# Six 0/1 matmul groups as one block of four banks behind the keys, in a mixture-of-experts stage

## The edit

The six `put` of a slot no longer stand between the steps of the keys. They form one block (`put_block`) between `do_keys` and `x_T`. Groups 0 to 5 write banks 6, 7, 4, 5, 6, 7; banks 4 and 5 are those that the values of the same slot write next. So `do_values(s, v)` now waits for the adds of groups 2 and 3 rather than for `s_yl`, and in the block only groups 4 and 5 need adds of the same block. In the tail the groups write banks 6, 7, 0, 1, 2, 3. DVE's `y_add` reads the bank given to it; its order, that of ACT, POOL and SP, and all sizes are as before.

```
-            def do_keys(s, c, j, p, put_of=None):
+            def put_block(s, p):
+                for g in range(6):
+                    if g in (0, 1) and (not isinstance(s, int) or s >= 1):
+                        pe.wait_ge(s_add, 6 * s - 1 + g)
+                    if g >= 4:
+                        pe.wait_ge(s_add, 6 * s - 3 + g)
+                    put(s, g, p, put_banks[g])
+
+            def do_keys(s, c, j, p):
...
-                    if put_of is not None and 1 <= k <= 6:
-                        put(put_of, k - 1, p)
...
+                if ahead_of_put:
                     pe.wait_ge(s_yl, 2 * s + v - 1)
+                elif not isinstance(s, int) or s >= 1:
+                    pe.wait_ge(s_add, 6 * s - 3 + v)
...
-                do_keys(s + 1, 4 + 8 * p, j, 1 - p, None if isinstance(s, int) and s == 0 else s - 1)
+                do_keys(s + 1, 4 + 8 * p, j, 1 - p)
+                if not isinstance(s, int) or s >= 1:
+                    put_block(s - 1, 1 - p)
                 if x_ahead:
                     x_T(s + 2, p, 16 * j + 32)
...
-            do_values(2 * prev + 3, 12, prev + 1, 1, 0)
+            do_values(2 * prev + 3, 12, prev + 1, 1, 0, ahead_of_put=True)
+            pe.wait_ge(s_add, 12 * prev + 12)
             for g in range(6):
-                put(2 * prev + 2, g, 0)
-            do_values(2 * prev + 3, 12, prev + 1, 1, 1)
+                put(2 * prev + 2, g, 0, end_banks[g])
+            do_values(2 * prev + 3, 12, prev + 1, 1, 1, ahead_of_put=True)
             for g in range(6):
-                put(2 * prev + 3, g, 1)
+                pe.wait_ge(s_add, 12 * prev + 13 + g)
+                put(2 * prev + 3, g, 1, end_banks[g])
```

More of the change, by code:

```diff
@@ L509, in spent @@
             return (c - XRING) // 2 + 1
+        put_banks, end_banks = (6, 7, 4, 5, 6, 7), (6, 7, 0, 1, 2, 3)
         turn_banks, logit_banks = [(3, 7), (0, 1), (2, 3)], (4, 5, 4)
@@ L1126, in y_lo, with y_add @@
                 nc.vector.tensor_tensor(yl[:, v, :], ps[4 + v], yh[:, v, :].bitcast(F32), ALU.subtract).then_inc(s_yl, 1)
-            def y_add(s, g):
+            def y_add(s, g, bank):
                 dve.wait_ge(s_put, 6 * s + g + 1)
                 rows_of = acc[:, g % NT, g // NT * HALF:(g // NT + 1) * HALF]
-                nc.vector.tensor_tensor(rows_of, ps[6 + g % 2], rows_of, ALU.add).then_inc(s_add, 1)
+                nc.vector.tensor_tensor(rows_of, ps[bank], rows_of, ALU.add).then_inc(s_add, 1)
             def dve_slot(s, p, first=False, x_ahead=True):
@@ L1135, in dve_slot @@
                     for g in range(6):
-                        y_add(s - 1, g)
+                        y_add(s - 1, g, put_banks[g])
                 if x_ahead:
@@ L1155, in _ @@
             for g in range(6):
-                y_add(2 * prev + 2, g)
+                y_add(2 * prev + 2, g, end_banks[g])
             for v in range(2):
@@ L1159, in _ @@
             for g in range(6):
-                y_add(2 * prev + 3, g)
+                y_add(2 * prev + 3, g, end_banks[g])
         @block.tensor
@@ L1374, in two_experts, with put @@
                     last.then_inc(s_spent, 1)
-            def put(s, g, p):
+            def put(s, g, p, bank):
                 v, t = g // NT, g % NT
@@ L1382, in put @@
                     pe.wait_ge(s_yl, 2 * s + v + 1)
-                if not isinstance(s, int) or 6 * s + g >= 2:
-                    pe.wait_ge(s_add, 6 * s + g - 1)
                 to = place[p][:, t * P:(t + 1) * P]
-                nc.tensor.matmul(ps[6 + g % 2], to, yh[:, v, :], start=True, stop=False)
-                nc.tensor.matmul(ps[6 + g % 2], to, yl[:, v, :], start=False, stop=True).then_inc(s_put, 1)
-            def do_keys(s, c, j, p, put_of=None):
+                nc.tensor.matmul(ps[bank], to, yh[:, v, :], start=True, stop=False)
+                nc.tensor.matmul(ps[bank], to, yl[:, v, :], start=False, stop=True).then_inc(s_put, 1)
+            def put_block(s, p):
[6 more added lines that the diff above has]
+            def do_keys(s, c, j, p):
                 pe.wait_ge(s_xa, s + 1)
@@ L1397, in do_keys, with do_values @@
                     two_experts(c + 2 * (k // 4), j, ps[0], xgT[p], k, k % 4, k == 0, k == DC - 1)
-                    if put_of is not None and 1 <= k <= 6:
-                        put(put_of, k - 1, p)
-            def do_values(s, c, j, p, v):
+            def do_values(s, c, j, p, v, ahead_of_put=False):
                 if v == 0:
                     pe.wait_ge(s_he, s + 1)
-                if not isinstance(s, int) or s >= 1:
+                if ahead_of_put:
                     pe.wait_ge(s_yl, 2 * s + v - 1)
+                elif not isinstance(s, int) or s >= 1:
+                    pe.wait_ge(s_add, 6 * s - 3 + v)
                 for k in range(EF):
```

## What the kernel has to compute

```
xt = layernorm(x)                                  # 384 x 1024
gates = sigmoid(xt @ expert_sel.T)                 # 384 x 32
sel_val, sel_idx = top_k(gates, 4)                 # four experts a token
scores = relu(einsum('nd,edf->nef', xt, keys)) * gate_full[:, :, None]   # keys: 32 x 1024 x 512
out = einsum('nef,efv->nv', scores, values)        # values: 32 x 512 x 1024
x = x + out
```

## The kernel as it stood

| | us |
|---|---|
| median of 3 runs | 874.13 (871.21 to 874.85) |
| the profiled execution's own time | 872.25 |
| its span | 870.4 |
| PE busy | 846.5 (97%) |
| DVE busy | 413.4 (47%) |
| ACT busy | 237.4 (27%) |

### Profiler output for the unedited kernel

One profiled execution on the slowest core, in us unless ns is written; L12 is line 12 of the kernel. 1 busy time (PEld: TensorE's weight loads), 2 busy tenths in 40 slices (PEclk: granted clock), 3 DMA queues, 4 the chain that ended last, 5 costly groups with the idle time before them and its releaser, 6 DMA issues.

```text
span 870.4 us, 11821 instructions
## 1 busy us (share of the span) xinstructions
PE 846.5 (97%) x4126; PEld 534.6 (61%) x4126; DVE 413.4 (47%) x903; ACT 237.4 (27%) x406; POOL 193.2 (22%) x199
## 2 busy tenths in 40 slices
PE   6999999999999999999999899999999999999997
PEld 6987879988988999964578433333333333333332
DVE  7589947643444354468547613333333333333334
ACT  3454312332332332268721111111111111111110
POOL 2033344453444400068700210000000000000000
PEclk9999999999999999999999699999999999999999
DMA  9943432333434343300059699999999999999921
GB/s 348 402 166 145 161 131 97 97 107 136 137 107 146 130 167 121 121 0 1 2 231 413 235 364 424 425 427 424 427 425 427 426 427 425 427 424 427 424 107 73
DMA packets 37464, 219.84 MB, mean 253 GB/s; under 512 B 8064, under 2 KB 8448, under 8 KB 12592
## 3 DMA queue, kind: packets, MB, share of 16 engines
q1 hardware_dynamic: 29232, 203.44, 57.8%
q0 software_dynamic: 7328, 15.05, 4.8%
q10 hardware_dynamic: 864, 0.83, 0.3%
HBM read 218.01 MB, written 4.43 MB: 256 GB/s over the span
## 4 chain that ended last, share of the span: by engine, by line
PE 89%; DVE 6%; issue 1%; DMA 1%; ACT 1%; POOL 1%; DVEq 0%; ACTq 0%; POOLq 0%
PE ps L1372 31%; PE ps L1167 13%; PE ps L1169 13%; PE ps L1168 13%; PE ps L1386 5%; PE ps L1387 3%; PE ps L1415 2%; PE ps L458 2%; PE ps L434 1%; PE ps L447 1%; PE ps L1423 1%; POOL pr L424 1%; PE ps L1249 1%; DMA ei<-in_edges 1%; DVE wl L852 1%
## 5 line engine op out<-in xcount | busy, mean ns | idle before, releaser
L852 DVE TENSOR_TENSOR wl<-raw,wh 128x1024 fp32r<-128x1024 f32 x88 | 108.1, 1230 | 131.9 <-ACT wh L688 131.5
L688 ACT ACTIVATE wh<-raw 128x1024 fp32r<-128x1024 f32 x88 | 93.0, 1060 | 210.4 <-PE ps L1169 210.1
L1372 PE MATMUL ps<-ring,xgT 128*64 128x512 f32 x576 | 147.9, 609 | 0.2 <-ACT xgT L778 0.2
L622 POOL DMA_INDIRECT plane<-code,idx x96 | 98.0, 1021 | 118.6 <-DMA plane<-code,idx 91.9
L1131 DVE TENSOR_TENSOR acc<-ps,acc 128x512 f32<-128x512 f32 x108 | 74.1, 691 | 98.7 <-PE ps L1387 98.7
L1167 PE MATMUL ps<-xnh,wh 128*128 128x384 f32 x256 | 87.0, 340 | 0.9 <-DVE xnl L952 0.9
L1169 PE MATMUL ps<-xnh,wl 128*128 128x384 f32 x256 | 86.4, 338 | 0.0
L1168 PE MATMUL ps<-xnl,wh 128*128 128x384 f32 x256 | 86.4, 338 | 0.0
L1126 DVE TENSOR_TENSOR yl<-ps,yh 128x512 fp32r<-128x512 f32 x36 | 24.9, 691 | 117.4 <-ACT yh L796 117.4
L1386 PEld LDWEIGHTS ps<-yh,place 128*128 128x128 f32 x108 | 20.1, 186 | 84.1 <-DVE acc L1131 67.8
L1372 PEld LDWEIGHTS ps<-ring,xgT 128*64 128x64 f32 x576 | 32.6, 135 | 62.7 <-issue 62.3
(11 more groups left out here) (203 smaller groups left out, 1322.2 us busy)
## 6 DMA issues: line engine op xcount, KB each, us to landing
ring<-in_keys SPq DMA_DIRECT2D x72, 1024.0 KB, 12.8
raw<-in_values SPq DMA_DIRECT2D x36, 1024.0 KB, 12.3
ring<-in_values SPq DMA_DIRECT2D x36, 1024.0 KB, 12.7
raw<-in_w_v SPq DMA_DIRECT2D x8, 1024.0 KB, 4.8
raw<-in_w_q SPq DMA_DIRECT2D x8, 1024.0 KB, 4.8
raw<-in_w_k SPq DMA_DIRECT2D x8, 1024.0 KB, 4.8
key_rows<-key_dram POOLq DMA_DIRECT2D x6, 1024.0 KB, 5.9
raw<-in_w_mq SPq DMA_DIRECT2D x4, 1024.0 KB, 9.1
```

The source lines that it names most:

```text
L622: nc.gpsimd.indirect_dma_start(plane[m], bass.IndirectOffsetOnAxis(idx[:, g:g + 1].bitcast(U32), 0), code[:, g:g + 1], None, bounds_check= ...
L688: nc.scalar.activation(wh[:, s % SUB], raw[:, c % RAW, 2 * (s % 2):2 * (s % 2) + 2, :], ACT.Copy)\
L852: nc.vector.tensor_tensor(wl[:, s % SUB], raw[:, (s // 2) % RAW, 2 * (s % 2):2 * (s % 2) + 2, :], wh[:, s % SUB].bitcast(F32), ALU.subtrac ...
L1372: last = nc.tensor.matmul(to[half, :], what[:, k, half], ring[(c + side) % XRING][:, kc, :], start=first, stop=fin)
```

## Forecast, written ahead of the run

PE alone bounds the kernel; its 32.9 us saving would give a span of 837.5, but the last landing plus following work gives 848.0, 22.4 us less than 870.4, and a median of 851.7 us; range 846.5 to 859, forecast's chance 73%.

## Timing with the edit

Faster: a run takes 2.6% less time than it did.

The changed kernel takes 850.29 us (median of 4 runs, 848.82 to 850.51), the kernel before 873.72 us (median of 4 runs, one more than in the table above). The ratio is 0.9737, with a 95% interval of 0.9714 to 0.9759. The profiled execution has a span of 847.3 us and took 850.34. The forecast was 848.0 for the span and 851.7 for the median.

What follows compares the result with a forecast made beforehand.

Steps and rivals of the forecast that it cites:

- What bounds the kernel before: Whole run: PE alone sets the end; the DMA stream is next, its last chunks landing 24 us before use.
- The change of kind, 0.35 us: Keys with puts between steps: each put pays 0.35 us for going from 64-column to 128-column weights and back.
- The block at 2.8 us, no waits: Put block behind the keys: twelve matmuls of 0.23 us, 2.8 us, with no wait for DVE's adds.
- the sum had 1.97: Slots 1 to 15: puts cost 4.77 us, the block 2.80, so each slot saves 1.97 us of PE time.
- the upper bound that I set aside: Block price from the old two-bank tail, 4.30 us, leaving 0.47 us saved a slot; costlier-block rival, 13%.
- Where PE meets the stream: Late slots: PE catches up with the landing chunks four or five slots before the end; from there landings count.
- The sum with the landings: End of run: each last landing plus PE work that must follow; latest 847.8, plus 0.2, a span of 848.0 us.
- PE's own saving, 32.9 us: All slots and tail, for PE alone: 32.9 us saved, a span of 837.5, which the landings do not allow.
- get faster with more in flight: Rival for the weight stream: more queued makes it faster, PE keeps all its gain, 841.2 us; 6%.
- that rule: Trainium skill's clock rule: waits for the next weights throttled PE in every tile; by it the 1.2 GHz rival is the outcome.
- this rival: Last slots: new waits drop TensorE to 1.2 GHz and it ends slower, the 22.4 us gain gone; 4%.
- the 1.6 that the sum had for the tail: Tail: 1.17 us saved on slot 16's puts and 0.45 on DVE's adds behind slot 17's last values.

## Looking back

### Why the prediction was right

- **What bounds the kernel before.** PE alone: halved loads (1.0007) and a second gather (1.0003) both change nothing.
- **The change of kind, 0.35 us.** Right: 19.48 us a slot with three fewer.
- **The block at 2.8 us, no waits.** It took 2.89, and a slot saves 2.05 where the sum had 1.97; the 7.09 for keys without puts, taken from slot 0, is 6.97 in the later slots. Four banks are needed for it: on two it took 4.25, close to the upper bound that I set aside.
- **Where PE meets the stream.** I wrote of four or five slots before the end and of waits from about slot 12; the first wait is in slot 10, seven slots before the end. The saving of a slot was 0.08 too small, and I projected the last landings back at an even pace. It did not touch the end, which hangs on the last landings alone.
- **The sum with the landings.** The step that decided. The first pair of the last values at 829.8 + 18.0 = 847.8; measured 829.4 and a span of 847.3, 17.9 behind it. It is a near tie, as it was in the sum: slot 17's keys stood there with 815.1 + 32.2 = 847.3, the trace has their landing at 814.87, and PE came from them to the first pair only 0.4 us before that was complete. No run tells the two landings apart. The median comes out 1.4 us below the forecast; half of that is the span's 0.7. The rest is scatter of the runs: the profiled run before lay 1.9 us below its median and this one on it, while 1.2 us more lie around its span.
- **PE's own saving, 32.9 us.** The halved loads show 34.2 by the spans and 34.6 from slot 1's keys to the last add; 11.1 to 11.5 of it are lost to the stream ("some 10 us").
- **The rivals.** The stream did not get faster with more in flight: 426 GB/s still, though 26/2.44, some 11 chunks, were queued instead of five. So the 435 GB/s of the Trainium skill, "DMA: Bandwidth & Descriptors", section "Where 436 GB/s comes from", did not come as a free gain. PE's clock stayed at 1.00 in every stretch behind 560 us, in spite of the waits; the longest wait that a matmul shows is 1.29 us. The kernel that the Trainium skill tells of in "TensorE: Matmul & The Clock Gate", section "HAM oscillation — how this bites in real kernels", waited 3 to 5 us each time. The prediction expected some 2 us a slot here, in up to four pieces, and yet let that rule stand for this kernel; the lengths differ. With the second gathers the clock did fall once, behind waits of 0.19 and 1.74 us, so that this rival stayed away here by a margin that no run measured.

### What to carry to other kernels

Two full resources are rarely equal: look for who waits, and read the last landings against the moment they are used. The smallest of these distances, with what is saved behind the last use, is about the most that a faster engine can gain: here 21.0 us for the first pair of the last values, and the 1.6 that the sum had for the tail. Sum each last landing with the work that must follow it, and take the latest: here it gave the span to 0.7 us. And group matmuls by the shape of their weights; but the banks decide whether a group is cheap.

### What the runs showed of the hardware

SP's issues of keys in the changed kernel, ns at least, in the median and at most:

```profile
L535 SPq DMA_DIRECT2D ring<-in_keys x56: 332/1964/5966, 527.1 to 788.6; - x56
```

With some 11 chunks of 1 MB in flight, estimated from 26/2.44, SP's issue of one more took 1.96 us, where it took 0.33 before. That fits an SP that is held until there is room, but no run varied the depth. Chunks landed 25.8 us after issue in the median and 30.0 at most, so some 12 were the most in flight, though the ring has 16 places. The chain of waits then puts 10% of the span on SP's queue:

```profile
PE 71%; SPq 10%; DMA 7%; DVE 6%; issue 2%; ACT 1%; POOL 1%; DVEq 0%; ACTq 0%; POOLq 0%
```

It is not SP that costs time; it is the full stream behind it, as the halved loads show. POOL's gathers still landed in about 8 us, past all those chunks.
